# A routed FFN on one core: whole-row fetches of the early tiles, quarters moved by SyncE, a new order of copies and gates

## The chip, the cores and the metric

The kernel runs on one core of a Trainium2 chip. The metric is the device time of one execution in microseconds (us). The kernel before was timed in three runs: median 981.09 us, lowest 977.37, highest 981.7.

## What is computed

For 4096 tokens (64 batches of 64 channels, 1024 features each) the reference mixes the channels of each batch with one of 16 matrices, sends each mixed token to the two experts out of 8 with the highest gate logits, and adds the mean of the two experts' outputs to the input:

```python
W = weights[condition]                                  # 64 x 64, one of 16 per batch
y = jnp.einsum('bct,bcd->bdt', x, W)
logits = y @ W_gate + b_gate                            # 8 experts
_, top_idx = jax.lax.top_k(logits, 2)
y_all = jax.nn.relu(jnp.einsum('bsd,edh->bseh', y, W_e) + b_e)
x = x + jnp.take_along_axis(y_all, top_idx[..., None], axis=2).mean(axis=2)
```

## The kernel before, in words

**Token stage.** The tokens are 32 token tiles of 128 rows (NTILE), in groups of four (G). For each tile `n`, SyncE (SP) loads x into one of four `rows` slots (L265), TensorE multiplies it with a block-diagonal matrix into `psO` (L490, `product`), ScalarE copies the result to `ys` and stores it to `y_dram` (L628 and L631, `y_out`), and VectorE transposes it into `turned` (L776). Once per group TensorE computes the gate logits (L501, `gate`), ScalarE copies them to `LT` (L637, `logits_out`), TensorE unstacks them into `psR` (L510 and L511, `unstack`), VectorE picks two experts per token (`choose`), TensorE ranks the tokens (L516 to L526, `ranks`), VectorE turns the ranks into slot addresses (`slots`), and GpSimd (POOL) scatters the token numbers into a table in DRAM (L379, `route`, eight indirect DMAs per group). The table has one region per expert.

**Expert stage.** The slots are processed in tiles of 128 rows. Each is fetched by its token numbers, transposed, split into a high and a low part (`a_hi` by ScalarE, `a_lo` by VectorE) and multiplied with the weights, which are split in the same way: three products of high and low parts, eight steps `k`, two halves, 48 matmuls per tile (L540). VectorE adds the bias (L879, `finish`), ScalarE applies relu (L652), and GpSimd adds the rows to `out` with an indirect accumulating DMA (L421 for early tiles, L433 later).

**Early tiles.** The first 7 tiles (EARLY) belong to expert 0 and start while tokens are still arriving. SP reads their slot numbers from the table (L275 and L277, `read_first`: four DMAs of 0.5 KB into `read_at`, one into `first`), VectorE makes row addresses of quarter rows (L866, `read_from`), GpSimd fetches each tile with four indirect DMAs of quarter rows (L393, `early`) into one of two buffers, VectorE transposes (L895), ScalarE and VectorE split (L658, L900). Three of the seven (MIXED) are multiplied between the last twelve token tiles, two steps `k` after each token product. From tile 7 on the tiles run in a loop, and from tile 9 on nothing of the token stage is left.

**The input in `out`.** Since results are accumulated into `out`, it must hold x before the first accumulation. SP stores the last 12 token tiles from their `rows` slots (L269, `store`); a slot is loaded again only when its store has landed (`s_xout`). The other 20 tiles are copied from DRAM to DRAM by 10 copies of two tiles (1 MB) each, one per token tile from `n` = 17 on, two in flight (L292, `copy`). GpSimd waits for all stores and copies ahead of its first accumulation (L453 to L455), and the fetch of tile 7 stands behind that in its program.

**What sets the order.** Each engine's program is written out by hand; each waits on semaphores only. The tables SPLITS, READS, FROM and TURNS say after which token tile a step of the early tiles stands. DMAs are issued from three queues: SP (q1), ScalarE (q10) and GpSimd (q0), and share 16 DMA engines.

```python
STORES = range(5 * G, NTILE)
left = range(0, 5 * G, 2)
READS = {G * t + 3 * G: t for t in range(EARLY)}
TURNS = {NTILE - 1 - G * MIXED + G * t: t for t in range(MIXED)}
```

Of the kernel before, what the change touches and what calls it, by code (L numbers as in the profile page):

```python
# [7 lines left out]
P = 128  # L8
# [19 lines left out]
def build(nc, x, itok, cond_w, gate_w, gate_b, exp_w, exp_b, out, y_dram, table):  # L28
    B, C, D = x.shape
# [11 lines left out]

    EARLY = 7
    MIXED = 3
# [23 lines left out]
    with ExitStack() as ctx:  # L67
# [18 lines left out]
        with ExitStack() as lent:  # L86
            lend("w_lo_0", [P, 2 * HALF])
            wgb = lend("wgb", [P, NB, R])
            wgc = lend("wgc", [P, NB, E])
            LT = lend("LT", [P, P])  # L90
            ident = lend("ident", [P, P])
            o_first = lend("o_first", [P, MIXED, D])
            read_at = lend("read_at", [P, Q, EARLY])
            from_q = lend("from_q", [P, EARLY, Q], U32)
            negs = lend("negs", [1, P])
# [11 lines left out]
        first = sb("first", [P, EARLY])  # L107
# [9 lines left out]
        toks = sb("toks", [P, NTILE])  # L117
# [15 lines left out]
        spare_i = bias[:, 0:2 * P].bitcast(I32)  # L133
        spare = bias[:, 2 * P:4 * P]
# [4 lines left out]
        fetched = [raw[:, 0, :], raw[:, 1, :]]  # L139
# [66 lines left out]
        s_yx = [sem(f"s_yx{i}") for i in range(2)]  # L206
# [3 lines left out]
        s_pat, s_toks = sem("s_pat"), sem("s_toks")  # L210
# [4 lines left out]
        s_from, s_to = sem("s_from"), sem("s_to")  # L215
# [6 lines left out]
        STORES = range(5 * G, NTILE)  # L222
        left = range(0, 5 * G, 2)
# [3 lines left out]
        READS = {G * t + 3 * G: t for t in range(EARLY)}  # L227
        FROM = {G * t + 3 * G + 2: t for t in range(EARLY)}
        TURNS = {NTILE - 1 - G * MIXED + G * t: t for t in range(MIXED)}
        TURNS[NTILE - 3] = MIXED  # L230

# [12 lines left out]
        def out_of(t):  # L244

            n, half, m = t
            return o_first[:, n, :] if isinstance(n, int) and n < MIXED else o_sb[m]
# [12 lines left out]
        with nc.Block() as block:  # L260

            @block.sync
            def _(sp):
# [7 lines left out]
                def read_first(t):  # L271

                    sp.wait_ge(s_sc[t], LAND)
                    for q in range(Q):
                        sp.dma_start(read_at[q * R:(q + 1) * R, :, t:t + 1].bitcast(U32), slots_by[:, :, t:t + 1],  # L275
                                     allow_slow_non_contiguous=True).then_inc(s_first[t], 16)
                    sp.dma_start(first[:, t:t + 1].bitcast(U32), slots_at[:, t:t + 1],  # L277
                                 allow_slow_non_contiguous=True).then_inc(s_first[t], 16)

# [8 lines left out]
                def copy(c):  # L288
# [3 lines left out]
                    sp.dma_start(out[at, :], x_rows[at, :]).then_inc(s_copy[c % 2], 16)  # L292
# [8 lines left out]
                for n in range(NTILE):  # L301
                    if n in READS:
                        read_first(READS[n])
                    if n in STORES:
                        store(n)
                    if n < NTILE - G:
                        sp.wait_ge(s_y, n + 1)
                        if n in STORES:
                            sp.wait_ge(s_xout[n % G], (n - STORES[0]) // G * 16 + 16)
                        load(n + G)  # L310
                    if n == STORES[0]:
                        sp.wait_ge(s_split, KD)
                        load_bias(0)
                    c = n - (STORES[0] - 3)
                    if 0 <= c < len(left):
                        copy(c)
                for t in range(NTILE // G - 3, EARLY):
                    read_first(t)
# [23 lines left out]
            def _(pool):  # L342
# [12 lines left out]
                nc.gpsimd.iota(spare_i, pattern=[[0, COLS]], base=0, channel_multiplier=1)  # L355
# [5 lines left out]
                pool.wait_ge(s_pat, 1)  # L361
                pool.dma_start(slots_at, spare.bitcast(U32)).then_inc(s_fill, 16)
# [11 lines left out]
                def route(g):  # L374
                    pool.wait_ge(s_adr, g + 1)
                    for r in range(2):
                        for a in range(Q):
# [3 lines left out]
                                in_=toks[:, n:n + 1].bitcast(U32), in_offset=None).then_inc(s_sc[g], 16)  # L381

                def early(t):

                    if t < 2:
                        pool.wait_ge(s_split, RAW + t + 1)
# [661 lines left out]
```

## Time and profile before

| what | value |
|---|---|
| median of 3 runs | 981.09 us |
| the profiled execution, its own time | 982.69 us |
| its span, first to last instruction | 981.0 us |
| TensorE (PE) busy | 881.1 us, 90% |
| VectorE (DVE) busy | 407.3 us, 42% |
| ScalarE (ACT) busy | 256.1 us, 26% |
| GpSimd (POOL) busy | 509.9 us, 52% |
| mean granted TensorE clock | 0.947 of full speed |
| read from and written to HBM | 102.29 MB, 70.94 MB |

All times in the views are counted from the start of the span. Busy matmul time is modelled from starts, so it says when TensorE has work and not how well it runs. "Idle before" is time that an engine spent before a group of instructions, with what ended it. The share of the DMA is the mean over 16 engines; transfers queued together can show a little over 1.

### The profile page before, as it was taken

The page shows a single profiled execution, that of the slowest core. Times are in us where ns is not written, and L with a number is a line of the kernel's source. Part 1 is how long each engine was busy: PE and PEld are TensorE (multiplying, and loading weights), DVE is VectorE, ACT ScalarE, POOL GpSimd, SP SyncE. Part 2 cuts the span into 40 slices and gives each one's busy share as a digit, 9 for nine tenths or more (in the row PEclk, how much of TensorE's full clock was granted, in tenths as well). Part 3 has the DMA queues.
Part 4 walks back from the last instruction along what each step waited for, and adds up shares of the span by engine and source line. Part 5 has one row for each costly group of instructions (what it writes and reads, how often), then busy time and mean ns, then how long its engine had stood idle before and what let it go on. Part 6 is the DMA issues. An engine that isn't in the chain of part 4 may idle for free.

```text
span 981.0 us, 16377 instructions
## 1 busy us (share of the span) xinstructions
PE 881.1 (90%) x4088; PEld 688.6 (70%) x4089; DVE 407.3 (42%) x522; ACT 256.1 (26%) x309; POOL 509.9 (52%) x560
## 2 busy tenths in 40 slices
PE   5876777668967999999999999999999999999993
PEld 3432455346755888888888888888888888888882
DVE  4754344316346532643354335433543372333220
ACT  4633222101124312421241124112421241121120
POOL 2254444053365676666546555665465557655511
PEclk9986888879987999999999999999999999999997
DMA  9987889630669855765466546654675465545422
GB/s 328 386 300 245 282 270 323 227 96 1 188 169 248 255 123 113 204 182 115 97 187 180 113 96 195 172 120 91 188 182 111 96 182 104 115 91 99 94 44 43
DMA packets 56166, 163.22 MB, mean 166 GB/s; under 512 B 18474, under 2 KB 19082, under 8 KB 55978
## 3 DMA queue, kind: packets, MB, share of 16 engines
q0 software_dynamic: 26720, 77.79, 36.1%
q1 hardware_dynamic: 23002, 67.66, 20.5%
q10 hardware_dynamic: 6416, 17.44, 4.5%
q8 instruction: 13, 0.21, 0.1%
q14 instruction: 15, 0.12, 0.0%
HBM read 102.29 MB, written 70.94 MB: 177 GB/s over the span
## 4 chain that ended last, share of the span: by engine, by line
PE 72%; DMA 8%; issue 7%; DVE 4%; another core or an unknown queue 2%; ACT 2%; SPq 2%; POOL 1%; ACTq 1%; DVEq 0%; POOLq 0%
PE psO L540 67%; DMA out<-rows 5%; PE psO L490 3%; PE psE L540 1%; DMA wgc<-wgc 1%; DMA rows<-in_x 1%; POOL rows L407 1%; PE psG L501 1%; ACT ys L628 1%; DMA ys<-slot_table 1%; SPq L275 1%; SPq L292 0%; DVE bias L895 0%; ACT w_hi L647 0%
## 5 line engine op out<-in xcount | busy, mean ns | idle before, releaser
L540 PE MATMUL psO<-w_hi,a_hi 128*128 (+1 forms) x1040 | 323.3, 392 | 19.9 <-DVE a_lo L917 15.3
L540 PE MATMUL psO<-w_hi,a_lo 128*128 (+1 forms) x1040 | 322.8, 392 | 0.0
L540 PE MATMUL psO<-w_lo,a_hi 128*128 (+1 forms) x1040 | 322.4, 391 | 0.0
L407 POOL DMA_INDIRECT rows<-y_rows,idx_g x248 | 255.0, 1028 | 108.1 <-issue 55.7
L540 PEld LDWEIGHTS psO<-w_hi,a_hi 128*128 128x128 f32 x1040 | 196.6, 190 | 62.8 <-issue 16.5
L540 PEld LDWEIGHTS psO<-w_hi,a_lo 128*128 128x128 f32 x1040 | 196.7, 189 | 41.2
L540 PEld LDWEIGHTS psO<-w_lo,a_hi 128*128 128x128 f32 x1040 | 196.6, 189 | 41.2
L917 DVE TENSOR_TENSOR a_lo<-ys,a_hi 128x1024 fp32r<-128x1024 f32 x62 | 75.9, 1225 | 112.6 <-ACT a_hi L664 58.3
L652 ACT ACTIVATE ys<-ys 128x1024 f32<-128x1024 f32 x33 | 35.0, 1061 | 263.4 <-DVE ys L879 241.2
L652 ACT ACTIVATE rows<-rows 128x1024 f32<-128x1024 f32 x33 | 35.0, 1060 | 255.0 <-DVE rows L879 228.5
L379 POOL DMA_INDIRECT slot_table<-toks,idx_all x64 | 65.0, 1015 | 60.2 <-DVEq L826 41.7
L879 DVE TENSOR_TENSOR rows<-psO,bias 128x1024 f32<-128x1024 f32 x33 | 40.4, 1224 | 121.7 <-PE psO L540 85.5
L879 DVE TENSOR_TENSOR ys<-psO,bias 128x1024 f32<-128x1024 f32 x32 | 39.1, 1223 | 120.7 <-PE psO L540 74.4
L490 PE MATMUL psO<-rows,raw 128*128 128x512 f32 x128 | 74.0, 713 | 16.5 <-DMA rows<-in_x 11.0
L906 DVE STREAM_TRANSPOSE ys<-rows 128x1024 f32<-128x1024 f32 x62 | 76.8, 1238 | 21.8 <-DMA rows<-y_rows,idx_g 21.8
L796 DVE TENSOR_TENSOR w_lo<-raw,w_hi 128x1024 f32 x56 | 65.4, 1221 | 34.6 <-ACT w_hi L647 17.8
L433 POOL DMA_INDIRECT out<-rows,idx_s x31 | 54.7, 1763 | 40.4 <-ACT rows L652 15.8
L433 POOL DMA_INDIRECT out<-ys,idx_s x31 | 55.5, 1789 | 38.8 <-ACT ys L652 17.3
L403 POOL COPY idx_g<-idx_all 128x4 uint32 x62 | 28.7, 462 | 83.4 <-issue 55.7
L664 ACT CAST a_hi<-ys 128x1024 fp32r<-128x1024 f32 x62 | 65.0, 1048 | 16.6 <-issue 11.1
L393 POOL DMA_INDIRECT raw<-y_rows,from_q x28 | 28.1, 1005 | 77.5 <-DVEq L867 70.8
L490 PEld LDWEIGHTS psO<-rows,raw 128*128 128x128 f32 x128 | 26.7, 224 | 45.3 <-issue 25.3
(128 smaller groups left out, 472.6 us busy)
## 6 DMA issues: line engine op xcount, KB each, us to landing
raw<-in_L_ffn_W_e SPq DMA_DIRECT2D x56, 512.0 KB
rows<-in_x SPq DMA_DIRECT2D x32, 512.0 KB
y_rows<-ys ACTq DMA_DIRECT2D x32, 512.0 KB
out<-rows SPq DMA_DIRECT2D x12, 512.0 KB
bias<-in_L_ffn_b_e SPq DMA_DIRECT2D x8, 512.0 KB
rows<-y_rows,idx_g POOLq DMA_INDIRECT x248
raw<-in_L_ffn_W_e POOLq DMA_DIRECT2D x4, 512.0 KB
bias<-in_L_ffn_W_e POOLq DMA_DIRECT2D x4, 512.0 KB, 7.5
```

What stands on the lines that cost most here:

```text
L379: pool.indirect_dma_start(out=table, out_offset=bass.IndirectOffsetOnAxis(ap=adr[:, g, r, a:a + 1], axis=0), in_=toks[:, n:n + 1].bitcast( ...
L403: nc.gpsimd.tensor_copy(idx_g[:, slot, :].unsqueeze(2), idx_all[:, :, bass.ds(c, 1)]).then_inc(s_ixg, 1)
L407: pool.indirect_dma_start(out=rows[:, slot, a * DQ:(a + 1) * DQ], out_offset=None, in_=y_parts, in_offset=bass.IndirectOffsetOnAxis(ap=idx ...
L433: pool.indirect_dma_start(out=out, out_offset=bass.IndirectOffsetOnAxis(ap=idx_s[:, m:m + 1], axis=0), in_=o_sb[m], in_offset=None, comput ...
L490: last = nc.tensor.matmul(psO[n % 2][:, h * BANK:(h + 1) * BANK], bd[:, s, :], rows[:, s, h * BANK:(h + 1) * BANK], start=True, stop=True)
L540: last = nc.tensor.matmul(ps[:, h * BANK:(h + 1) * BANK], a[:, p, k * P:(k + 1) * P], w[:, bass.ds(slot + (k * H + h * BANK), BANK)], star ...
L652: nc.scalar.activation(out_of(t), out_of(t), ACTF.Relu, scale=0.5).then_inc(s_out, 1)
L664: nc.scalar.copy(a_hi[:, m % 2, :], ys[:, m % 2, :]).then_inc(s_ahi, 1)
L796: V.tensor_tensor(w_lo[:, bass.ds(at, H)], raw[:, k, :], w_hi[:, bass.ds(at, H)], ALU.subtract).then_inc(s_split, 1)
L879: V.tensor_tensor(out_of(t), ps[:, :], bias[:, bass.ds((e % 2) * H, H)], ALU.add).then_inc(s_bo, 1)
L906: V.transpose(ys[:, p, :].rearrange("p (k a i) -> p k a i", k=KD, a=Q), rows[:, p, :].rearrange("p (a k j) -> p k a j", k=KD, a=Q)).then_i ...
L917: V.tensor_tensor(a_lo[:, p, :], ys[:, p, :], a_hi[:, p, :], ALU.subtract).then_inc(s_alo, 1)
```

## The change

- **Copies.** Only the last 4 token tiles are stored from their slots (12 before); 14 copies (10 before) take the rest. They start at `n` = MIX = 24 (17 before); eight follow token tiles, six come after the last token tile. Each copy is written as `(r o) d -> o r d` with `o` = 2, on both sides.
- **Early tiles.** `read_at` and `from_q` are gone. GpSimd fetches an early tile as whole rows with one indirect DMA (L414) into the single buffer `fetched`; SP then moves it to `quarters` with 16 DMAs of 32 partitions by 1 KB (L294, `to_quarters`), and VectorE transposes from there. The fetch of tile `t` waits for the quarters of tile `t - 1`; the quarters of tile `t` wait for the transpose of tile `t - 1`.
- **Mixed tiles.** Two of the seven are multiplied between token tiles (24 to 31); tile 2 comes right after the last token tile.
- **Gate.** The 32 matmuls of a group's gate are issued in two halves, `unstack` and `ranks` come one or two token tiles later.
- **Small things.** The last fetch of an early tile stands behind the first accumulation on GpSimd; token numbers are kept as integers; the routes of groups 0 and 1 come after two more weight loads.

```diff
-    MIXED = 3
+    MIXED = 2
+    FIRST = 3
...
-        STORES = range(5 * G, NTILE)
-        left = range(0, 5 * G, 2)
+        STORES = range(NTILE - G, NTILE)
+        left = range(0, NTILE - G, 2)
+        MIX = NTILE - G * MIXED
...
-        READS = {G * t + 3 * G: t for t in range(EARLY)}
...
+        READS = {MIX - 8 + G * t: t for t in range(G)}
+        QUARTERS = {MIX - 4 + G * t: t for t in range(MIXED + 1)}
...
+                def to_quarters(t):
+
+                    if t:
+                        sp.wait_ge(s_zt, t)
+                    else:
+                        sp.wait_ge(s_split, RAW + 2)
+                    sp.wait_ge(s_yx, t * 16 + 16)
+                    for a in range(Q):
+                        for c in range(Q):
+                            sp.dma_start(quarters[a * R:(a + 1) * R, c * DQ:(c + 1) * DQ],
+                                         fetched[c * R:(c + 1) * R, a * DQ:(a + 1) * DQ]).then_inc(s_quart, 16)
...
-                    sp.dma_start(out[at, :], x_rows[at, :]).then_inc(s_copy[c % 2], 16)
+                    sp.dma_start(out[at, :].rearrange("(r o) d -> o r d", o=2),
+                                 x_rows[at, :].rearrange("(r o) d -> o r d", o=2)).then_inc(s_copy[c % 2], 16)
...
-                for t in range(NTILE // G - 3, EARLY):
-                    read_first(t)
+                read_first(G)
+                read_first(G + 1)
+                to_quarters(MIXED + 1)
+                for c in range(NTILE - MIX, len(left)):
+                    copy(c)
+                read_first(EARLY - 1)
+                for t in range(MIXED + 2, EARLY):
+                    to_quarters(t)
...
-                    for a in range(Q):
-                        pool.indirect_dma_start(
-                            out=fetched[t % 2][:, a * DQ:(a + 1) * DQ], out_offset=None,
+                    pool.wait_ge(s_first[t], 16)
+                    pool.indirect_dma_start(
+                        out=fetched, out_offset=None, in_=y_dram[0:P + (t + 1) * G * P, :],
...
                 scatter_early(0)
+                early(EARLY - 1)
+                scatter_early(1)
                 pool.wait_ge(s_idx, 1)
                 gather(tile(0, EARLY))
```

SP's queue, before, around token tiles 20 to 22 (a load of x, the expert's bias, copies, stores of `rows`):

```order
L269 DMA out<-rows 128x1024 [waits s_xin0]
L265 DMA rows<-in_x 128x1024 [waits s_xout0,s_y]
L281 DMA bias<-in_L_ffn_b_e 128x1024 [waits s_split]
L292 DMA out<-in_x 16x16384 [waits s_copy1]
L269 DMA out<-rows 128x1024 [waits s_xin1]
L265 DMA rows<-in_x 128x1024 [waits s_xout1,s_y]
L292 DMA out<-in_x 16x16384 [waits s_copy0]
```

The same queue of the changed kernel at token tiles 24 to 26 (L273 loads x, L309 is the copy, L294 with `raw<-raw` the quarters):

```order
L294 DMA raw<-raw 32x256 [waits s_yx,s_zt]
L294 DMA raw<-raw 32x256 x15
L282 DMA first<-slot_table 128x1 [waits s_sc2]
L298 DMA bias<-in_L_ffn_b_e 128x1024 [waits s_split]
L309 DMA out<-in_x 2x128x1024
L273 DMA rows<-in_x 128x1024 [waits s_y]
L309 DMA out<-in_x 2x128x1024
L273 DMA rows<-in_x 128x1024 [waits s_y]
L309 DMA out<-in_x 2x128x1024 [waits s_copy0]
```

No load waits for a store any more, and the copy's shape went from 16x16384 to 2x128x1024.

The end of that queue's token stage in the changed kernel, from the quarters of tile 3 to those of tile 5:

```order
L294 DMA raw<-raw 32x256 [waits s_yx,s_zt]
L294 DMA raw<-raw 32x256 x15
L309 DMA out<-in_x 2x128x1024 [waits s_copy0]
L309 DMA out<-in_x 2x128x1024 [waits s_copy1]
L309 DMA out<-in_x 2x128x1024 [waits s_copy0]
L309 DMA out<-in_x 2x128x1024 [waits s_copy1]
L309 DMA out<-in_x 2x128x1024 [waits s_copy0]
L309 DMA out<-in_x 2x128x1024 [waits s_copy1]
L282 DMA first<-slot_table 128x1 [waits s_sc6]
L294 DMA raw<-raw 32x256 [waits s_yx,s_zt]
L294 DMA raw<-raw 32x256 x15
L294 DMA raw<-raw 32x256 [waits s_yx,s_zt]
```

The quarters of tiles 4, 5 and 6 stand behind the last six copies, each of which waits for the copy before the last.

## Rows read from the trace of the kernel before

**Rows 1.** Page, part 1: busy us and share of the span
```profile
PE 881.1 (90%) x4088; PEld 688.6 (70%) x4089; DVE 407.3 (42%) x522; ACT 256.1 (26%) x309; POOL 509.9 (52%) x560
```

**Rows 2.** Stretches: length, busy (x) of PE, PEld, DVE, ACT, POOL, clock, DMA share, GB/s
```profile
10.00:40.00 30.00, 22.31 (x115) 9.46 (x113) 16.01 (x34) 15.46 (x29) 1.07 (x2) 0.94 1.03 415
...
110.00:200.00 90.00, 67.66 (x398) 45.12 (x396) 33.95 (x76) 20.39 (x33) 30.09 (x31) 0.87 0.81 272
200.00:250.00 50.00, 36.74 (x194) 27.00 (x194) 19.59 (x58) 5.43 (x6) 23.18 (x23) 0.86 0.11 28
...
310.00:981.00 671.00, 654.89 (x2879) 541.67 (x2878) 269.19 (x226) 170.24 (x168) 374.71 (x411) 0.99 0.57 135
```

**Rows 3.** Chain that ended last, 108 to 193 us: start, us, what
```profile
108.30 0.33 SPq L265
...
109.87 10.98 DMA out<-rows
120.91 0.34 SPq L265
...
153.44 0.33 SPq L265
...
177.78 11.36 DMA out<-rows
189.20 3.28 DMA rows<-in_x
```

**Rows 4.** What SP's queue waited for, 0 to 310 us
```profile
SPq L309 <- DMA out<-rows: 44.0, 5, 10.8
```

**Rows 5.** Timeline of PE: start, us, instruction, in brackets the idle time before
```profile
24.41 3.60 PE L490 MATMUL psO<-rows,raw 128*128 128x512 f32 x4 [4.01 <-DVEq L785]
...
71.01 3.68 PE L490 MATMUL psO<-rows,raw 128*128 128x512 f32 x8
...
291.28 0.73 PE L540 MATMUL psO<-w_hi,a_hi 128*128 x2 [2.29 <-DVE a_lo L917]
...
309.21 1.22 PE L540 MATMUL psO<-w_hi,a_hi 128*128 x2 [6.77 <-DVE a_lo L917]
```

**Rows 6.** Timeline of SP's queue: last loads ahead of the first copies
```profile
73.13 1.93 SPq L265 DMA_DIRECT2D rows<-in_x  x2
75.09 1.25 SPq L292 DMA_DIRECT2D out<-in_x  x1
```

**Rows 7.** SP's issues of small DMAs (L275) and of copies (L292): duration ns min/median/max
```profile
L275 SPq DMA_DIRECT2D read_at<-slot_table x28: 302/454/1283, 54.8 to 214.6; - x28
...
DMA to landing us min/median/max: 2.1/3.9/6.7
L292 SPq DMA_DIRECT2D out<-in_x x10: 515/524/1248, 75.1 to 177.2; - x10
```

**Rows 8.** Page, parts 2 and 3: packets, and queues with packets, MB, share of 16 engines
```profile
DMA packets 56166, 163.22 MB, mean 166 GB/s; under 512 B 18474, under 2 KB 19082, under 8 KB 55978
...
q0 software_dynamic: 26720, 77.79, 36.1%
q1 hardware_dynamic: 23002, 67.66, 20.5%
q10 hardware_dynamic: 6416, 17.44, 4.5%
q8 instruction: 13, 0.21, 0.1%
q14 instruction: 15, 0.12, 0.0%
```

**Rows 9.** Chain that ended last, the fetch and the split of early tile 6
```profile
250.18 2.52 DMA raw<-y_rows,from_q
252.70 0.27 issue
252.97 1.26 DVE bias L895
```

**Rows 10.** Timelines of POOL, ACT and DVE: an early fetch, high and low parts, weight splits
```profile
250.18 0.95 POOL L393 DMA_INDIRECT raw<-y_rows,from_q  x1 [0.30 <-issue]
...
254.25 1.05 ACT L658 CAST a_hi<-bias 128x1024 fp32r<-128x1024 f32 x1 [6.19 <-DVE bias L895]
...
255.33 1.23 DVE L900 TENSOR_TENSOR a_lo<-bias,a_hi 128x1024 fp32r<-128x1024 f32 x1 [1.12 <-ACT a_hi L658]
...
303.03 4.63 DVE L796 TENSOR_TENSOR w_lo<-raw,w_hi 128x1024 f32 x4 [2.32 <-issue]
```

**Rows 11.** Who waited for whom, 0 to 400 us: total us, times, longest
```profile
ACT LT L637 <- remote: 43.2, 3, 22.1
```

More of the change, by code:

```diff
@@ L91, in build @@
             ident = lend("ident", [P, P])
-            o_first = lend("o_first", [P, MIXED, D])
-            read_at = lend("read_at", [P, Q, EARLY])
-            from_q = lend("from_q", [P, EARLY, Q], U32)
+            o_first = lend("o_first", [P, FIRST, D])
             negs = lend("negs", [1, P])
@@ L205, in build @@
         s_first = [sem(f"s_first{i}") for i in range(EARLY)]
-        s_yx = [sem(f"s_yx{i}") for i in range(2)]
+        s_yx, s_quart = sem("s_yx"), sem("s_quart")
         s_yg = [sem(f"s_yg{i}") for i in range(2)]
@@ L273, in read_first @@
                     sp.wait_ge(s_sc[t], LAND)
[L274 to L277, printed above, removed]
+                    sp.dma_start(first[:, t:t + 1], slots_at[:, t:t + 1],
                                  allow_slow_non_contiguous=True).then_inc(s_first[t], 16)
+                def to_quarters(t):
[8 more added lines that the diff above has]
+                                         fetched[c * R:(c + 1) * R, a * DQ:(a + 1) * DQ]).then_inc(s_quart, 16)
                 def load_bias(e):
@@ L492, in product, with gate @@
                     last.then_inc(s_y, 1)
-                def gate(g):
-                    if g:
-                        pe.wait_ge(s_LT, g)
-                    pe.wait_ge(s_turn, g * G + G)
-                    for b in range(NB):
+                def gate(g, half):
+                    if half == 0:
+                        if g:
+                            pe.wait_ge(s_LT, g)
+                        pe.wait_ge(s_turn, g * G + G)
+                    for b in range(half * (NB // 2), (half + 1) * (NB // 2)):
                         j = b % Q
@@ L861, in schedule @@
                     dve.sem_inc(s_sched, 1)
-                def read_from(t):
-                    dve.wait_ge(s_first[t], 16 * (Q + 1))
-                    own(V.tensor_scalar(from_q[:, t, :], read_at[:, :, t], float(Q), part_q[:, :], ALU.mult, ALU.add))
-                    dve.sem_inc(s_from, 1)
                 def to_out(to, src, empty):
@@ L917, in parts, with first_out @@
                     V.tensor_tensor(a_lo[:, p, :], ys[:, p, :], a_hi[:, p, :], ALU.subtract).then_inc(s_alo, 1)
-                for n in range(NTILE):
-                    g = n // G - 1
-                    k = n - (NTILE - G * MIXED)
-                    if k >= 0 and k % G == 0:
-                        early_lo(k // G)
-                    if n == NTILE - 2:
-                        early_lo(MIXED)
-                    if g >= 0 and n % G == 2:
-                        choose(g)
+                def first_out(lo, hi):
+                    for t in range(lo, hi):
+                        dve.wait_ge(s_first[t], 16)
+                    own(V.tensor_copy(first_f[:, lo:hi], first[:, lo:hi]))
+                    to_out(first_to[:, lo:hi], first_f[:, lo:hi], behind[:, lo:hi])
+                    dve.sem_inc(s_to, 1)
+                for n in range(NTILE):
+                    if n in LOWS:
+                        early_lo(LOWS[n])
+                    if n in UNSTACK:
+                        choose(UNSTACK[n])
                     turn_tokens(n)
```

212 lines of the change are left out of this document (108 added, 104 removed).

## Prediction

> **What bounds the kernel now.** I read the page first: TensorE is busy for 90% of the span and no other engine comes near [rows 1]. That average hides two regimes, so the stretches come next [rows 2]. From 310 us to the end TensorE has work for 654.9 of 671 us at a granted clock of 0.99 (2.4 GHz); the change touches nothing of that loop. Before 310 us it is not the bound: from 10 to 40 us the DMA engines are full (share 1.03, 415 GB/s), from 110 to 200 us they run at 0.81, and from 200 to 250 us they are all but idle (0.11) while the last early tiles are prepared. So the time is "when does tile 9 start" (309.2 us [rows 5], the last tile that had to wait for its input) plus the 671.8 us behind it, and only the first number can move.
>
> The chain of waits says what sets it [rows 3]: from 108 to 189 us it alternates between SP issuing a load of x and the landing of a store that held the load's slot. SP waited 44.0 us in five waits for such stores [rows 4]. A token tile takes some 11 us there (108.3, 120.9 and so on up to 189.2: eight loads in 81 us), where it took (74.7 - 28.0)/12 = 3.9 us earlier, from the end of token product 5 to that of product 17 [rows 5].
>
> **The part that gains.** Without eight of the stores no load waits for a store. At 3.9 us per tile SP reaches token tile 24 seven tiles after tile 17 (73.1 us [rows 6]), at 73 + 27 = 100 us. In its queue stand two new sets of quarters, 16 issues of about 0.5 us each (0.454 for a small DMA, 0.524 for a copy [rows 7]): 8 us a set, 16 us, with four loaded slots as partial cover. I put all of it on the path: the first copy is issued at about 117 us. Before, SP issued the load of this step at 153.4 us [rows 3], so 36 us are won by then. Bounds: 100 us, if the loads in flight cover the quarters, and 135 us, if the waits for the logits (43.2 us in three [rows 11]) come twice as before; what the halved gate does to them is inside these bounds. Its matmuls are the same, so I cost it at nothing.
>
> **Edits with one answer.** `read_at` and `from_q` save 28 issues on SP and 7 small VectorE steps, four fetches become one and save three issues of 1.25 us per tile on POOL; all lie beside other work, except in the last tiles, where they are counted below. The dropped conversions at the start are under a microsecond. One mixed tile less moves 48 matmuls behind the token stage and adds none.
>
> **The part that loses: the copy's shape.** The 10 copies of before were 16x16384 elements. The packet counts show how they ran [rows 8]: 56166 - 55978 = 188 packets have 8 KB or more, 13 + 15 of them are instruction packets, and 160 remain: 16 per copy, its leading count. Now the copy is 2x128x1024, as the order shows. How many engines a copy of leading count 2 uses is in no row. From below it is 16 engines: 1.05 MB at 415 GB/s [rows 2], 2.5 us a copy. From above it is two: 1.05 MB over 2/16 of 415 GB/s, 51.9 GB/s, 20.2 us. I take two, since the only thing that the rows tie the split to is the leading count.
> The Trainium skill ("DMA: Bandwidth & Descriptors", the section on why a DMA increments its semaphore by 16) states that a DMA runs on the largest number of engines up to 16 that divides the slowest dimension of both sides, and that on the SP queue these are the lowest-numbered ones. By that rule the old copy had 16 engines, with which the packet count agrees, and the new one has two, always the same two; the sum by it is the 1172 us below, and without it the 945 us of the first rival. No row here shows a DMA on two engines.
>
> **What hangs on the copies.** At most two are in flight, and with two engines for all of them they run one after the other: 14 x 20.2 = 283 us. Other transfers need the same two engines for their sixteenth: about 25 of 0.5 MB fall into that time (4 loads, 8 stores of y, 4 stores of x, the bias, the fetches and quarters of early tiles 2 to 4), each 0.52 MB/16 at 25.9 GB/s = 1.3 us, 32 us; I take 30. The last copy lands at 117 + 283 + 30 = **430 us**. Two things wait for that. On SP the quarters of tiles 4 to 6 stand behind the last six copies; those of tile 4 are issued when copy 11 has landed and, if transfers of one queue pass an engine in order, land with copy 13, at 430 us. On POOL the first accumulation waits for all copies, and behind it stand the fetch of tile 6 and that of tile 7. Nothing covers this: until then the loads of tokens 29 to 31 and the quarters of tiles 2 and 3 sit behind copies too, and TensorE has only tiles 0 to 3.
>
> **From there to tile 9**, counted from 430 us. Transpose, high and low part: 1.26 + 1.05 + 1.23 and handovers = 3.7 us [rows 9, 10], then 10.9 us of matmuls (8 steps of 1.36) and 1 or 2 more when the clock starts at 0.5. A fetch: issue 1.0 and 2.5 to landing [rows 9, 10]. Quarters: 8 us of issue, 2.1 us of landing (the least of rows 7). A cycle is thus 3.5 + 8 + 2.1 = 14 us: quarters of tile 5 at +14, of tile 6 at +28, so tile 6 starts at +32 and ends at +43. Tile 7's fetch stands ahead of that. Tiles 7 and 8 follow at 11 us each, +65; the weight split of 4.6 us [rows 10] stands ahead of tile 9's low part, as before: +70. Tile 9 starts at 430 + 70 = 500 us where it started at 309.2.
>
> **The sum.** 500 + 671.8 = 1171.8 us of span. The profiled execution took 1.7 us more than its span, and the median of the runs is 1.6 us under the profiled execution, so the two cancel: **1172 us**.
>
> Its own range: the first copy between 100 and 135 us; 20.2 us a copy, or 24.9 us if queue q1's average holds (20.5% of 16 x 981 us over 67.66 MB is 47.6 us of one engine per MB [rows 8]), which adds 66 us; the shares of others 15 to 35 us. If later transfers of SP can pass the copies, only POOL's wait remains, and tile 6 starts 14 us earlier. That makes 1125 to 1265 us.
>
> **Rivals.**
> *The copy still spreads over 16 engines* (the other side: faster). Place: each `out<-in_x`. A copy costs 2.5 us. Tokens 24 to 31 then take 45 us (8 copies and some 18 transfers of 0.5 MB, 18 MB at 415 GB/s, about what TensorE needs: 8 x 4.7 us and two gates), to 162 us; quarters of tile 3, 10 us; six copies, 15 to 18 us; quarters of tile 4, 10 us: 200 us in place of 430, and 200 + 70 + 671.8 = 942, I say **945 us**. It decides wherever a copy takes under about 5 us: 14 copies x 5 us no longer reach beyond the quarters. For it: idle DMA engines from 200 to 250 us are where the copies would fit, and 44 us of waits do go. Against it: the leading count.
> *Rows of 4 KB between two DRAM tensors cost what POOL's queue pays* (slower still). q0 spent 36.1% of the engines' span on 77.79 MB, 72.8 us of one engine per MB [rows 8]: 38 us a copy on two engines, 117 + 535 + 30 + 742 = **1424 us**. Against it: most of q0's packets are scattered rows and single words, and the copy's rows are neither.
>
> **How the numbers follow.** Two engines at the rate of the load stream: 0.84. Sixteen engines: 0.10, the whole of faster. Two engines at q0's rate: 0.04. Within 0.5% of before (about what a measurement of this kernel can tell from no change) would need a rate between the two bounds at which gain and loss just cancel: 0.02. Slower is 0.84 + 0.04 = 0.88. The forecast's own range leaves out a tenth of its 0.84; widened a little, to 1115 to 1280 us, it holds some 0.8 of the whole, and neither rival is in it.
>
> **What would show it.** The profile after should have SP's queue waiting for copies, some 20 us at a time (14 copies, over 250 us in total); a DMA share near 2/16 and some 50 GB/s from about 160 to 430 us; TensorE idle in most of it, with tile 3 alone near 290 us; POOL's first accumulation and the quarters of tile 4 at 430 us; no packets over 8 KB but the instruction packets; and the loop from tile 9 on as long as before. Right up to there but wrong in size: copies at 25 us. Wrong altogether: a DMA share above 0.5 while copies run, and tile 9 ahead of 300 us.

## The result and the profile after

The changed kernel takes 1181.37 us (median of 10 runs, 1175.57 to 1198.8) against 983.61 us for the kernel before on the same chip (10 runs, 975.58 to 988.39): the ratio is 1.2016, 95% interval 1.1973 to 1.2059. Forecast were 1172 us, between 1115 and 1280, and slower with a chance of 0.88. The sign, the main mechanism and the size came out. Medians, here and below, are of all executions; ratios and intervals leave out those more than 1.5% above the fastest of their kernel (e7 had one of 1259.19 us). The profiled execution took 1190.39 us over a span of 1188.7 us, some 9 us more than the median; the bookkeeping below is against that span.

The page of the changed kernel: busy time, the DMA share and GB/s in 40 slices of 29.7 us, and packets.

```profile
PE 887.7 (75%) x4088; PEld 691.2 (58%) x4089; DVE 405.4 (34%) x516; ACT 256.1 (22%) x309; POOL 490.1 (41%) x539
...
DMA  9976521321211115887576448447546656454432
GB/s 340 340 250 240 178 100 68 113 99 68 82 53 53 53 62 139 217 267 185 126 184 187 95 106 240 105 98 243 106 101 183 157 106 162 103 108 100 98 62 40
DMA packets 59315, 166.88 MB, mean 140 GB/s; under 512 B 15638, under 2 KB 19830, under 8 KB 59286
```

TensorE is busy 6.6 us longer than before [rows 1], so of the 207.7 us that the span grew some 201 us are idle time. The DMA row stands at 1 in slices 12 to 15 (327 to 446 us), with 53 GB/s in three of them. No large packets: 59315 - 59286 = 29 packets have 8 KB or more, which is 13 + 16 instruction packets (q8, q14). The 160 large ones of before [rows 8] are gone.

Stretches of the changed kernel, columns as in [rows 2]:

```profile
160.00:200.00 40.00, 12.63 (x84) 6.21 (x84) 1.25 (x1) 1.01 (x1) 0.00 (x0) 0.59 0.23 87
...
360.00:400.00 40.00, 0.00 (x0) 0.00 (x0) 0.00 (x0) 0.00 (x0) 0.00 (x0) 0.50 0.13 53
518.00:1188.00 670.00, 654.56 (x2886) 541.07 (x2884) 270.35 (x227) 170.55 (x168) 374.16 (x410) 0.99 0.56 135
```

For 40 us none of the five engines does anything at all; 2/16 of the DMA engines' time is taken (0.13) at 53 GB/s, which is 1.05 MB in 19.8 us. The granted clock there is 0.50 (1.2 GHz), on an engine that had stood still. The last row is the loop: 670 us with 654.6 us of PE, as before [rows 2].

The timeline of SP's queue (start, us, instruction, count; times of a group run from its first issue to its last):

```profile
132.87 0.77 SPq L309 DMA_DIRECT2D out<-in_x  x1
134.12 12.51 SPq L273 DMA_DIRECT2D rows<-in_x  x1
...
194.14 19.50 SPq L277 DMA_DIRECT2D out<-rows  x1
...
317.22 91.05 SPq L309 DMA_DIRECT2D out<-in_x  x6
408.32 19.64 SPq L282 DMA_DIRECT2D first<-slot_table  x1
428.07 47.79 SPq L294 DMA_DIRECT2D raw<-raw  x48
```

The first copy is issued at 132.87 us. From then on SP moves at the pace of the copies: six in 91.05 us, then a read of slot numbers of 0.5 KB that takes 19.64 us to issue, and only then the quarters of tiles 4 to 6. What SP waited for, from 0 to 520 us, and the landing of the four stores (source view of L277: duration of the issue, then time to landing):

```profile
SPq L273 <- PE psO L513: 106.2, 20, 19.6
SPq L309 <- DMA out<-in_x: 55.1, 5, 15.1
```

```profile
L277 SPq DMA_DIRECT2D out<-rows x4: 13316/19501/22511, 194.1 to 264.2; - x4
...
DMA to landing us min/median/max: 34.2/34.3/36.9
```

And TensorE and GpSimd at the end of the token stage (in brackets the idle time before and what ended it):

```profile
328.42 0.21 PE L541 MATMUL psR<-mask,raw 128*128 128x32 bf16 x1 [63.19 <-DVEq L842]
448.46 1.22 PE L565 MATMUL psO<-w_hi,a_hi 128*128 128x512 f32 x2 [102.59 <-DVE a_lo L922]
464.96 1.22 PE L565 MATMUL psO<-w_hi,a_hi 128*128 128x512 f32 x2 [2.48 <-DVE a_lo L922]
484.07 1.22 PE L565 MATMUL psO<-w_hi,a_hi 128*128 128x512 f32 x2 [6.43 <-DVE a_lo L922]
...
517.66 0.61 PE L565 MATMUL psO<-w_hi,a_hi 128*128 x2
```

```profile
445.06 0.99 POOL L414 DMA_INDIRECT raw<-y_rows,first  x1 [103.64 <-DMA raw<-raw]
446.36 1.62 POOL L440 DMA_INDIRECT out<-o_first,first_to  x1 [0.30 <-issue]
```

Early tile 4 starts at 448.46 us after 102.59 us of idleness, tiles 5 and 6 at 464.96 and 484.07, and tiles 7, 8 and 9 follow without a gap, tile 9 at 517.7 us. 1188.7 - 517.7 = 671.0 us lie behind it. The whole loss stands ahead of tile 9: 517.7 - 309.2 = 208.5 us. GpSimd's first accumulation (L440) follows the fetch of tile 5 by 0.30 us: the fetch waited 103.64 us for the quarters of tile 4, and the wait for the copies behind it added nothing.

### The profile page after: what moved, and what is told of

It is laid out like the page before. It is cut to its first block, busy times and chain, and to the rows that moved or that the text cites. A ratio compares the mean times of both kernels' runs of the same rounds, so it can differ in the third digit from the quotient of the medians.

```text
span 1188.7 us, 16424 instructions
## 1 busy us (share of the span) xinstructions
PE 887.7 (75%) x4088; PEld 691.2 (58%) x4089; DVE 405.4 (34%) x516; ACT 256.1 (22%) x309; POOL 490.1 (41%) x539
## 2 busy tenths in 40 slices
DMA packets 59315, 166.88 MB, mean 140 GB/s; under 512 B 15638, under 2 KB 19830, under 8 KB 59286
## 4 chain that ended last, share of the span: by engine, by line
PE 62%; SPq 13%; issue 12%; DMA 7%; another core or an unknown queue 2%; DVE 1%; POOL 1%; ACT 1%; ACTq 0%; POOLq 0%; DVEq 0%
PE psO L565 58%; SPq L277 6%; DMA rows<-in_x 5%; SPq L294 4%; PE psO L513 3%; SPq L282 2%; DMA raw<-raw 1%; DMA wgc<-wgc 1%; POOL slot_table L401 1%; PE psG L525 1%; SPq L309 0%; DMA raw<-y_rows,first 0%; SPq L273 0%; DVE bias L917 0%
## 5 line engine op out<-in xcount | busy, mean ns | idle before, releaser
L565 PE MATMUL psO<-w_hi,a_hi 128*128 (+1 forms) x1072 | 336.1, 395 | 112.7 <-DVE a_lo L922 111.5
L565 PE MATMUL psO<-w_lo,a_hi 128*128 (+1 forms) x1072 | 334.3, 393 | 0.2 <-issue 0.2
L565 PE MATMUL psO<-w_hi,a_lo 128*128 (+1 forms) x1072 | 333.8, 393 | 0.0
L565 PEld LDWEIGHTS psO<-w_hi,a_hi 128*128 128x128 f32 x1072 | 203.6, 191 | 157.2 <-DVE a_lo L922 112.8
L565 PEld LDWEIGHTS psO<-w_lo,a_hi 128*128 128x128 f32 x1072 | 204.0, 190 | 43.6 <-issue 0.7
L565 PEld LDWEIGHTS psO<-w_hi,a_lo 128*128 128x128 f32 x1072 | 203.7, 190 | 43.4 <-issue 0.4
L414 POOL DMA_INDIRECT raw<-y_rows,first x7 | 7.0, 996 | 297.9 <-DMA raw<-raw 183.7
L513 PE MATMUL psO<-rows,raw 128*128 128x512 f32 x128 | 79.1, 752 | 33.7 <-DMA rows<-in_x 29.5
L917 DVE STREAM_TRANSPOSE bias<-raw 128x1024 f32<-128x1024 f32 x7 | 8.7, 1246 | 270.5 <-DMA raw<-raw 270.5
L687 ACT CAST a_hi<-bias 128x1024 fp32r<-128x1024 f32 x7 | 7.3, 1044 | 276.0 <-DVE bias L917 276.0
```

What stands on the lines that cost most here:

```text
L513: last = nc.tensor.matmul(psO[n % 2][:, h * BANK:(h + 1) * BANK], bd[:, s, :], rows[:, s, h * BANK:(h + 1) * BANK], start=True, stop=True)
L565: last = nc.tensor.matmul(ps[:, h * BANK:(h + 1) * BANK], a[:, p, k * P:(k + 1) * P], w[:, bass.ds(slot + (k * H + h * BANK), BANK)], star ...
```

## The experiments

Twelve kernels ran, in four groups, each group beside the kernel before on one chip. Ratios are against that kernel. An experiment on the changed kernel that did nothing would show 1.20; "slower" and "faster" below are against the kernel before unless another is named.

**1. How many engines a copy has.** The one line of the copy, three ways, in the changed kernel.

```diff
-                    sp.dma_start(out[at, :].rearrange("(r o) d -> o r d", o=2),
-                                 x_rows[at, :].rearrange("(r o) d -> o r d", o=2))
e1_copy_plain:
+                    sp.dma_start(out[at, :], x_rows[at, :])
e2_copy_rows_128:
+                    sp.dma_start(out[at, :].rearrange("(o r) d -> r o d", o=2),
+                                 x_rows[at, :].rearrange("(o r) d -> r o d", o=2))
e3_copy_four:
+                    sp.dma_start(out[at, :].rearrange("(r o) d -> o r d", o=4),
+                                 x_rows[at, :].rearrange("(r o) d -> o r d", o=4))
```

> The changed kernel with its copies written as before (16x16384 elements, 64 KB pieces); nothing else is changed. Theory (the copies run on two engines, one after the other, 22 us each from 133 to 441 us): a copy costs some 3 us, the quarters of tile 4 land near 210 to 225 us, tile 9 starts near 285 to 300 us, about 955 to 970 us in all. Rival 1 (the 112 quarter moves on SyncE and the single fetch buffer cost the time): above 1100 us. Rival 2 (rows of 4 KB are what is slow, not the number of engines): the same 955 to 970 us here, so this run alone does not tell it from the theory.

> The changed kernel with the copies still in rows of 4 KB, but with the leading count 128 in place of 2 (row pairs 128 rows apart: 128x2x1024). Theory (the leading count sets the number of engines): 16 engines, within 1% of the run with plain copies, 955 to 975 us. Rival 2 (rows of 4 KB from DRAM to DRAM are slow): within 3% of the changed kernel, 1150 to 1200 us.

> The changed kernel with the copies' leading count 4 in place of 2 (4x64x1024). Theory: four engines, half the time per copy (10.1 us alone, 11 to 12 us with the others' share), so the last copy lands at 133 + 14 x 11.5 = 294 us and the span is 294 + 747 = about 1040 us (747 us is what the changed kernel took behind its last copy). Rival 1 (quarters): no change, 1180 us. Rival 2 (row size): no change, 1180 us.

| kernel | copy | us, median | ratio | 95% | six copies issued in | packets under 512 B |
|---|---|---|---|---|---|---|
| changed | 2x128x1024 | 1181.37 | 1.2016 | 1.1973 to 1.2059 | 91.05 us | 15638 |
| e3 | 4x64x1024 | 1033.17 (of 1033.17 and 1050.7) | 1.048 | none, one run | 45.68 us | 15666 |
| e2 | 128x2x1024 | 956.95 | 0.975 | 0.9672 to 0.9828 | 16.75 us | 15834 |
| e1 | 16x16384 | 952.33 | 0.9663 | 0.9609 to 0.9717 | 16.62 us | 15834 |

The page's line on packets of e2, and SP's queue in e1 and in e3:

```profile
DMA packets 59511, 166.89 MB, mean 175 GB/s; under 512 B 15834, under 2 KB 20026, under 8 KB 59482
```

```profile
175.37 16.62 SPq L309 DMA_DIRECT2D out<-in_x  x6
192.03 0.58 SPq L282 DMA_DIRECT2D first<-slot_table  x1
192.71 43.80 SPq L294 DMA_DIRECT2D raw<-raw  x48
```

```profile
219.51 45.68 SPq L309 DMA_DIRECT2D out<-in_x  x6
```

e2 came inside its expected range, e3 within 1% of its sum, and e1 3 us below its range. The rival by which the quarters and the single buffer cost the time falls, since e1 has both. Two more things are settled. First, the time follows the leading count: 91.05, 45.68 and 16.75 us for six copies with leading counts 2, 4 and 128. (The order of the rows changes with it in e2, but not the size of a piece; a leading count of 2 over two halves of 128 adjacent rows was not tried.) Second, rows of 4 KB are close to free when they are spread: e2 moves the same 256 rows a copy as the changed kernel, with 59511 packets in place of 56151 in e1, and is within 0.9% of e1 (the intervals overlap). So the second rival of the prediction (rows of 4 KB at q0's rate) falls.

The count of engines itself is not printed in any view; the small packets bear on it. Between the kernels only the copies differ, and their small packets differ by 196 = 14 x 14 (changed to e2), by 168 = 14 x 12 (e3 to e2) and by nothing (e1 to e2). If a transfer ends with one small packet on each engine that it uses, 14 copies on 2, 4 and 16 engines differ from 16 by just 14 x (16 - 2), 14 x (16 - 4) and 0. That is an inference from the differences, and the times and the DMA share of 0.13 fit it.

The Trainium skill ("DMA: Bandwidth & Descriptors", the section on why a DMA increments its semaphore by 16) states the rule that the prediction cited: the largest number of engines up to 16 that divides the slowest dimension of both sides. These runs agree, at 2, 4 and 128, by the times and the packet differences above.

**2. The shape alone, in the kernel before.**

```diff
-                    sp.dma_start(out[at, :], x_rows[at, :]).then_inc(s_copy[c % 2], 16)
+                    sp.dma_start(out[at, :].rearrange("(r o) d -> o r d", o=2),
+                                 x_rows[at, :].rearrange("(r o) d -> o r d", o=2)).then_inc(s_copy[c % 2], 16)
```

> The kernel before with its ten copies written as 2x128x1024, nothing else. Theory: ten copies of 20 us and the other transfers' share of some 50 us on the same two engines, from 75 us on; loads and stores of x stand behind them in SyncE's queue, the last load is issued near 290 to 330 us in place of 189 us, and the time is 1080 to 1130 us. Rival 1 (it is the quarters and not the copies): 975 to 990 us.

Measured: 1141.65 us, ratio 1.1596 (1.1516 to 1.1677), above the upper end of what was expected. SP's waits and TensorE's idle steps in it:

```profile
SPq L310 <- DMA out<-rows: 106.4, 8, 16.0
```

```profile
216.04 3.78 PE L491 MATMUL psO<-rows,raw 128*128 128x512 f32 x4 [17.54 <-DMA rows<-in_x]
242.42 3.78 PE L491 MATMUL psO<-rows,raw 128*128 128x512 f32 x4 [17.17 <-DMA rows<-in_x]
```

A token tile takes 26.4 us, not 20 and a little: each step holds a copy, the share of a store on the same two engines, and the load that waits for that store. Packets under 512 B are 18334 where they were 18474 [rows 8]: 140 = 10 copies x 14. Against the 985.76 us of the kernel before beside it, the shape alone thus costs some 156 us, without any of the change's other parts.

**3. What the copies hold: SP's queue or GpSimd's wait.** Both stand behind the last copy. Here the copies have the same shape and place but go to a tensor that nothing reads (so 28 of the 32 token tiles of the output lack x), and GpSimd's wait for them stands at the program's end.

```diff
-                    sp.dma_start(out[at, :].rearrange("(r o) d -> o r d", o=2),
+                    sp.dma_start(scratch[at, :].rearrange("(r o) d -> o r d", o=2),
...
-                for j in range(2):
-                    pool.wait_ge(s_copy[j], (len(left) + 1 - j) // 2 * 16)
```

> The changed kernel, copies as 2x128x1024, but written into a DRAM tensor that nothing reads, and GpSimd's wait for them moved to its end: 28 of the 32 token tiles of the output lack x. Theory (the copies hold SyncE's queue, and with it the quarters of tiles 4 to 6): only the 14 us are saved by which tile 6's fetch comes earlier, 1160 to 1180 us. Rival (the wait ahead of the first accumulation is what holds): 950 to 1000 us.

Measured: 1183.44 us, ratio 1.2023 (1.1945 to 1.2102), 3 us above the range of the theory and no change against the changed kernel. SP's queue is what holds, and the rival falls. The 14 us that the theory expected to save were not there: the fetch of tile 6 waits for the quarters of tile 5 in both kernels. Its rows are those of the changed kernel 9 us earlier:

```profile
307.76 91.61 SPq L309 DMA_DIRECT2D scratch<-in_x  x6
399.42 19.66 SPq L282 DMA_DIRECT2D first<-slot_table  x1
```

**4. What the change is worth without the shape, and which part of it.** e1 says 3.4% faster. The kernel before with the change's store rule alone (only the last four token tiles are stored from their slots, 14 copies, as they were shaped before):

```diff
-        STORES = range(5 * G, NTILE)
-        left = range(0, 5 * G, 2)
+        STORES = range(NTILE - G, NTILE)
+        left = range(0, NTILE - G, 2)
...
-                        if n in STORES:
-                            sp.wait_ge(s_xout[n % G], (n - STORES[0]) // G * 16 + 16)
```

> The kernel before with one part of the change alone: 4 stores and 14 copies (16x16384, one per token tile from 17 on) in place of 12 stores and 10 copies; no load waits for a store. Theory (the gain of 33 us that the plain copies uncover is the 44.0 us of waits for stores): most of it is there, 945 to 965 us. Rival (the gain comes from the copies' later start at token tile 24 and from the gate and quarters): 975 to 990 us.

Measured: 973.14 us (969.65 to 975.11), ratio 0.9883 (0.9844 to 0.9923), between the two theories. The waits of SP for stores are gone (44.0 us [rows 4]), and the last load goes out at 154.30 us where it was 189.20 [rows 3], 35 us earlier. But tile 9 moved from 309.21 [rows 5] to only 299.99:

```profile
299.99 1.22 PE L538 MATMUL psO<-w_hi,a_hi 128*128 x2 [5.07 <-DVE a_lo L915]
```

So 35 us of earlier loads became 9 us of earlier tile 9. Two early tiles that wait for their input start at 220.14 and 235.31 us, where they started at 230.24 and 245.41: most of the 35 us is lost ahead of them, to what was not followed up. If the parts add up, about a third of e1's 3.4% is the store rule, and the rest comes with the other parts (whole rows, quarters by SP, the order), which, but for the gate, were not tried one by one.

**5. The gate in halves.** A group's gate is 64 matmuls, 32 in each half (512 for the eight groups), and not 32 in all as the section on the change has it. e1 with the two halves of each group back to back, as before.

```diff
                     if n in GATE:
                         gate(GATE[n], 0)
+                        gate(GATE[n], 1)
...
-                    if n in GATE2 and n in GATE:
-                        gate(GATE2[n], 1)
```

> The changed kernel with plain copies and the gate of groups 0 to 6 issued whole again at its first half's place; unstack and ranks stay where the change put them. Theory (halving moves no work and hides at most a few waits for the logits): within 0.5% of the run with plain copies, 948 to 957 us. Rival (halving is what shortened the waits for the logits): 958 to 970 us.

Measured: 944.64 us, ratio 0.9595 (0.9552 to 0.9637). That was a miss: 0.8% below e1, which had run in another group of runs. So both ran once more, side by side.

> The kernel of e1_copy_plain once more, on the same chip as e11_whole_again, to settle what the gate in halves costs. Theory (the halves put a wait for PSUM and a copy of logits behind each half, and a group of two tokens then takes 14.5 us in place of 13.0): 950 to 955 us, 6 to 10 us more than e11_whole_again. Rival (the difference was one of chips): within 3 us of it.

> The kernel of e7_whole_gate once more beside e10_plain_again. Theory: 943 to 947 us, below e10_plain_again by 6 to 10 us. Rival: within 3 us of it.

Measured: halves 955.72 us, ratio 0.9716 (0.9672 to 0.9759); whole 945.44 us, ratio 0.9633 (0.9599 to 0.9666). The medians differ by 10.3 us, and by 9.5 us (954.45 and 945.0) for the executions that the ratios count: the upper edge of the theory. The intervals do not overlap. TensorE's timeline shows the gate of one group of four token tiles in each (L524 is the gate, L512 the token product, L534 the first step that needs the logits). First halves (e10), then whole (e11):

```profile
53.39 1.94 PE L524 MATMUL psG<-turned,wgb 128*32 128x128 f32 x32
55.26 2.01 PE L512 MATMUL psO<-rows,raw 128*128 128x512 f32 x4
57.20 1.08 PE L524 MATMUL psG<-turned,wgb 128*32 128x128 f32 x32
58.21 1.98 PE L512 MATMUL psO<-rows,raw 128*128 128x512 f32 x4
64.05 0.41 PE L534 MATMUL psR<-stack,LT 128*128 128x32 f32 x2 [3.86 <-issue]
```

```profile
52.71 2.18 PE L524 MATMUL psG<-turned,wgb 128*32 128x128 f32 x64
54.82 3.70 PE L512 MATMUL psO<-rows,raw 128*128 128x512 f32 x8
59.20 0.41 PE L534 MATMUL psR<-stack,LT 128*128 128x32 f32 x2 [0.68 <-issue]
```

With the gate whole, two token products stand between it and the step that needs the logits, and that step waits 0.68 us; with halves one product stands behind the second half, and it waits 3.86 us (1.07 us in the group before). The stretch from 40 to 75 us, columns as in [rows 2], e10 and then e11:

```profile
40.00:75.00 35.00, 26.20 (x165) 11.94 (x169) 22.47 (x57) 16.52 (x31) 18.17 (x20) 0.82 0.86 329
```

```profile
40.00:75.00 35.00, 30.25 (x263) 16.23 (x263) 27.83 (x65) 21.57 (x40) 21.04 (x22) 0.95 0.98 381
```

With halves TensorE is busy for less of this stretch (26.20 against 30.25 us), the granted clock is lower (0.82 against 0.95), and the loads move more slowly (329 against 381 GB/s). The first copy goes out at 127.12 us in e10 and at 115.45 us in e11. One profile of each is a weak witness, though: over all profiles the clock of this stretch is 0.77 to 0.95 with halves and 0.90 to 1.00 with the gate whole, and e3, with halves, issues its first copy at 113.79 us. The difference in time is shown by the two pairs of kernels; that it comes from the wait for the logits, and how much of it from the clock, is not.

**6. The tail: fetch, quarters, tile.** In e1 and e7 the starts of tiles 4, 5 and 6 lie 16 to 19 us apart, since a fetch waits until the quarters of the tile before have left the one buffer. First the cheap try: e1 with the last six copies in pairs between the sets of quarters, and on GpSimd the fetch of tile 6 moved up and the second accumulation put behind the gather of tile 7.

```diff
-                for c in range(NTILE - MIX, len(left)):
-                    copy(c)
-                read_first(EARLY - 1)
+                c = NTILE - MIX
                 for t in range(MIXED + 2, EARLY):
+                    copy(c)
+                    copy(c + 1)
+                    c += 2
+                    if t == EARLY - 1:
+                        read_first(t)
                     to_quarters(t)
```

> A version meant to beat both: the changed kernel with plain copies (16x16384), and at the end of SyncE's queue two copies ahead of each of the quarter sets of tiles 4, 5 and 6 in place of six copies ahead of all three; on GpSimd the fetch of tile 6 ahead of the wait for the copies. In the run with plain copies six copies took 16.6 us (175.4 to 192.0 us) between the quarters of tile 3 and of tile 4, and TensorE idled 11.0 us ahead of tile 4 and 2.3 us ahead of tile 5. Theory (the quarters of tiles 4 to 6 are the end of the chain once the copies are quick): about 10 us less, 938 to 948 us. Rival (the copies are then late and hold the first accumulation, and with it the fetch of tile 7): 950 to 960 us.

Measured: 960.43 us, ratio 0.9751 (0.9703 to 0.98), a miss. SP's queue shows why:

```profile
189.74 10.04 SPq L294 DMA_DIRECT2D raw<-raw  x16
...
221.72 0.58 SPq L282 DMA_DIRECT2D first<-slot_table  x1
233.99 10.06 SPq L294 DMA_DIRECT2D raw<-raw  x16
```

The quarters of tile 4 go out 3 us earlier than in e1 (189.74 against 192.71), but the read of tile 6's slot numbers stands behind the last pair, so that tile's fetch and quarters come late, and VectorE waited 20.2 us for the same read ahead of its work on tile 5. The expected sum had not counted this step.

Then a second buffer for the fetches of tiles 4 and 6 (one more 4 KB slot of `raw`, free at that time), on e7; the gathers of tiles 7 and 8 go ahead of GpSimd's accumulations, and one step of VectorE (`schedule`) behind its work on tile 4:

```diff
-        fetched, quarters = raw[:, 0, :], raw[:, 1, :]
+        fetched, quarters = [raw[:, 0, :], raw[:, 3, :]], raw[:, 1, :]
...
                 for t in range(MIXED + 2, EARLY):
                     to_quarters(t)
+                    if t == MIXED + 2:
+                        read_first(EARLY - 1)
+                    copy(c)
+                    copy(c + 1)
+                    c += 2
```

> e7_whole_gate with one addition on the tail: the fetches of tiles 4 and 6 get a buffer of their own, so that a fetch no longer waits for the quarters of the tile before; SyncE's last copies stand in pairs between the sets of quarters, and POOL's first accumulation behind the fetches. Theory (after the copies are cheap, the starts of tiles 4 to 6 are a chain of fetch, quarters issue and landing, 16.5 and 19.1 us a tile in e7_whole_gate): the fetch leaves the chain, tiles 4 to 6 start some 13.5 us apart, tile 6 at 222 to 228 us where it was at 238.8, and the whole takes 927 to 937 us. Rival (the copies between the quarters, or VectorE's order, put the time back, as in e5_interleaved): tile 6 not before 234 us, 940 to 950 us.

Measured: 947.42 us, ratio 0.9646 (0.9613 to 0.968), the rival's time, beside 945.44 us for e7's kernel on the same chip. Yet tile 6 did start at 224 us, as the theory said. TensorE's idle steps behind it, and GpSimd's third accumulation (L450):

```profile
260.09 1.22 PE L574 MATMUL psO<-w_hi,a_hi 128*128 x2 [13.87 <-DVE a_lo L945]
277.71 0.80 PE L574 MATMUL psO<-w_hi,a_hi 128*128 x2 [4.35 <-DVE a_lo L945]
```

```profile
246.35 1.55 POOL L450 DMA_INDIRECT out<-o_first,first_to  x1 [4.69 <-DMA out<-o_first,first_to]
```

VectorE splits the next expert's weights only when three accumulations are in, since their sources lie where the weights go. With the gathers put ahead of them, the third was issued at 246.35 us (228.74 in e7), and the split came at 253.93: the 14.7 us won at tile 6 came back as 13.87 + 4.35 us ahead of tiles 8 and 9. Neither of the two expected theories had that step. The last run moves the copies one set of quarters forward and two accumulations ahead of the gathers:

```diff
+                for j in range(2):
+                    pool.wait_ge(s_copy[j], (len(left) + 1 - j) // 2 * 16)
+                scatter_early(0)
+                scatter_early(1)
...
                 gather(tile(0, EARLY))
                 gather(tile(0, EARLY + 1))
-                for j in range(2):
-                    pool.wait_ge(s_copy[j], (len(left) + 1 - j) // 2 * 16)
-                for t in range(4):
-                    scatter_early(t)
+                scatter_early(2)
+                scatter_early(3)
```

> e9_second_buffer with its two late steps moved forward: the pairs of copies each stand one set of quarters earlier in SyncE's queue (the last copy is then issued near 206 us in place of 220), and GpSimd's first two accumulations ahead of the gathers of tiles 7 and 8. Theory (what e9_second_buffer won, tile 6 at 224 us in place of 239, went into 13.9 and 4.4 us of TensorE idle ahead of tiles 8 and 9, because VectorE's split of the weights waits for the third accumulation, which came at 246.4 us): the third accumulation comes near 231 us, the idle ahead of tile 8 falls to 1 to 4 us, and the kernel takes 930 to 938 us, 0.8 to 1.5% less than e7_whole_gate. Rival (something else holds the split of the weights or tile 8, their loads for one): idle of 8 us or more stays ahead of tiles 8 and 9, and the time stays at 942 to 948 us.

Measured: 938.92 us (931.65 to 944.78), ratio 0.9559 (0.9523 to 0.9595), against 0.9646 for e9 and 0.9633 for e7's kernel in e11, whose intervals it does not reach. It does reach that of e7 itself (0.9552 to 0.9637), and it ran on a third chip, not beside either: by the ratios it is faster than e9, and its gain over e7's kernel, 0.4 to 0.8%, is likely but not settled. The time is 1 us above the range of the theory, and the third accumulation came at 240.06 us, not 231, so the theory's mechanism holds and its size does not quite. The rows are of an execution of 944.78 us:

```profile
217.58 1.22 PE L576 MATMUL psO<-w_hi,a_hi 128*128 128x512 f32 x2 [3.33 <-DVE a_lo L930]
230.67 0.74 PE L576 MATMUL psO<-w_hi,a_hi 128*128 128x512 f32 x2 [0.48 <-DVE a_lo L930]
244.05 0.78 PE L576 MATMUL psO<-w_hi,a_hi 128*128 x2 [2.16 <-DVE a_lo L947]
272.00 1.22 PE L576 MATMUL psO<-w_hi,a_hi 128*128 x2 [4.30 <-DVE a_lo L947]
```

The idle ahead of tile 8 is gone (2.16 us stand ahead of tile 7), tiles 4 to 6 start 13 to 15 us apart, and what is left is 4.30 us ahead of tile 9. This version is 4.4% faster than the kernel before and 20% faster than the changed one.

## Why the prediction was right

Step by step, against the profiled execution:

- **First copy issued:** forecast 117 us (bounds 100 and 135), measured 132.87. This is the term that was mis-sized, by 16 us in this execution, close to the upper bound of 135 us. Seven profiled runs have the same program up to that point (the changed kernel, e1 to e3, e5, e8, e10); in them the first copy goes out at 113.79 to 132.87 us, 124 us on the average, so the typical miss is 7 us. Two things the prediction had costed too low: the sixteen issues of a set of quarters take 11.1 to 12.6 us in these runs, some 0.7 us each, where 8 us were allowed; and the halved gate, costed "at nothing", is worth 8 to 10 us of the total (part 5). Together they are more than the typical miss; the loaded slots, which the sum did not count as cover, may have hidden the rest.
- **A copy on two engines:** forecast 20.2 us, from 2/16 of 415 GB/s. Measured 53 GB/s at a DMA share of 0.13, 19.8 us. The chosen row, the load stream, was the right one of the two.
- **14 copies with others' share:** forecast 283 + 30 = 313 us from the first issue to the last landing. The quarters of tile 4, which stand behind the last copy, were in at 444.8 us: 312 us after the first issue. Forecast 430, measured 444.8; the whole difference is the first term. One step on the way was wrong and cost nothing: these quarters were to be issued when copy 11 had landed. It had landed by 401.9 us, when copy 13 was issued, but they went out from 428.07 us on, since the read of slot numbers ahead of them took 19.64 us to issue.
- **From there to tile 9:** forecast 70 us, measured 517.7 - 444.8 = 73 us. The steps are 16.5 and 19.1 us (tiles 5 and 6) where 14 were forecast, again mostly the longer issue of quarters; less was needed behind them.
- **The loop from tile 9:** forecast 671.8 us, measured 671.0.

The sum errs by 16 + 3 - 1 (copies) - 1 (loop) = 17 us on this execution's span. The median of all runs is 9 us below this execution, and so the forecast lies 9 us under the median, inside its range. That the forecast is within 1% of the median is in part luck: how much of the 17 us another execution would show, this one profile cannot tell. The upper end of the prediction's own range is 1261 us by its terms and not 1265; nothing hangs on it.

The things named to look for: waits of SP for copies, "some 20 us at a time, over 250 us in total", came in another form. Only 55.1 us in five waits are waits for a copy. The rest is the issue of whatever stands behind two copies in the queue, and the tile loads' waits for TensorE, which was itself late. The DMA share near 2/16 and 50 GB/s are there, tile 3 alone too (329 us, 290 forecast), the accumulation at 446 us, no large packets, the loop of equal length.

The prediction put the wait on SP's queue and on GpSimd's wait alike. e8 parts them: the queue alone is enough, and GpSimd's wait costs nothing beside it. The reverse, the slow copies out of the way of the quarters with GpSimd's wait left, was not tried.

The first rival (16 engines, 945 us) is e1, where its condition was made true: 952.33 and 955.72 us on two chips, 7 to 11 us above its price, about what the halved gate costs. With the gate whole it is 944.64 and 945.44. So the prediction's account of the rest of the change holds too.

## What to carry to other kernels

A DMA's outermost dimension is part of its cost: six copies of 1 MB took 91, 46 or 17 us with 2, 4 or 128 outermost, and a reordering of rows with 2 outermost turned a 3.4% gain into a 20% loss. Where a tensor must be copied row by row, put the large count outermost, as e2 does with 128. And ask of each slow transfer what stands behind it on the queue that issues it: here nothing needed the copies soon, and the whole loss was in the loads and quarters behind them. When a chain is shortened, look for the next wait that depended on something you moved (e5, e9), before counting the gain.

## What the runs showed that was not expected

- **An issue that takes 19.5 us.** A store's issue takes 590 ns in e1 and 19501 ns (medians of four) when two copies on two engines are queued; a read of 0.5 KB took 19.64 us. With four engines (e3) the four stores took 2.11 to 11.83 us. The profile counts this as the instruction's own duration, not as a wait before it. Why it takes that long no view says; a copy on two engines takes about as long (19.8 us). In the chain from 130 to 320 us these issues are the largest part:

```profile
by line: SPq L277 39.4%; DMA rows<-in_x 27.4%; SPq L294 11.2%; SPq L282 11.2%; DMA raw<-raw 3.7%; SPq L309 2.9%; PE psO L513 2.0%; SPq L273 1.5%; issue 1.1%; DVE bias L917 0.6%; SPq L291 0.0%
```

  How much may be queued before this happens, the runs do not say; the kernel never has more than two copies in flight.
- **Rows of 4 KB cost next to nothing** between two DRAM tensors when they are spread over all engines: six copies in 16.75 us (e2) against 16.62 us (e1).
- **The number of engines leaves a mark on the page**: the packets under 512 B fall by 12 and by 14 a copy when the leading count goes from 16 or 128 to 4 and to 2, as they would with one small packet on each engine used.
- **Splitting a short burst of matmuls in two** to let other work through cost 0.7 to 0.9%. It moved the second half closer to the step that needs its result, which is a likely cause and not a shown one.
